# Last stage of a graph network block: scores in two halves, placed between the tiles of z, with maxima and exponentials by halves

**Trace summary.** One profiled execution on the slowest core, in us unless ns is written; L12 is line 12 of the kernel. 1 busy time (PEld: TensorE's weight loads), 2 busy tenths in 40 slices (PEclk: granted clock), 3 DMA queues, 4 the chain that ended last, 5 costly groups with the idle time before them and its releaser, 6 DMA issues.

```text
span 648.4 us, 9344 instructions
## 1 busy us (share of the span) xinstructions
PE 616.1 (95%) x3503; PEld 521.5 (80%) x3503; DVE 535.2 (83%) x508; ACT 426.7 (66%) x418; POOL 7.6 (1%) x17
## 2 busy tenths in 40 slices
PE   7887999998899999999999999999999999999897
PEld 5676888887867888888888888888888887996564
DVE  6996999998888888888888888888888885675774
ACT  5656888886757666776677667766776771361463
POOL 1000000000000000000000000000000000000000
PEclk9999999999999999999999999999999999999999
DMA  8993989897856999999999999999999994574000
GB/s 348 417 427 141 394 355 364 353 364 312 335 210 236 385 361 374 353 373 362 362 374 351 364 366 353 370 360 378 349 356 380 345 386 197 195 246 189 1 2 26
DMA packets 22496, 201.18 MB, mean 310 GB/s; under 512 B 2757, under 2 KB 3141, under 8 KB 7882
## 3 DMA queue, kind: packets, MB, share of 16 engines
q1 hardware_dynamic: 22474, 200.89, 79.9%
HBM read 200.48 MB, written 0.39 MB: 310 GB/s over the span
## 4 chain that ended last, share of the span: by engine, by line
PE 64%; DVE 18%; ACT 10%; issue 5%; DMA 2%; POOL 0%; ACTq 0%; SPq 0%; DVEq 0%
PE ps L1223 17%; PE ps L1224 17%; PE ps L1225 17%; DVE wlo L759 7%; ACT whi L451 7%; DVE wlo L817 3%; PE ps L1535 3%; DMA raw<-stream_d 2%; PE ps L1470 2%; PE ps L1642 1%; PE ps L1650 1%; PE ps L1659 1%; DVE yb L924 1%; PE ps L1278 1%; ACT whi L457 1%
## 5 line engine op out<-in xcount | busy, mean ns | idle before, releaser
L759 DVE TENSOR_TENSOR wlo<-raw,whi 128x3072 fp32r<-128x3072 f32 (+2 forms) x107 | 347.7, 3251 | 52.1 <-ACT whi L451 51.5
L451 ACT ACTIVATE whi<-raw 128x3072 fp32r<-128x3072 f32 (+2 forms) x107 | 287.5, 2688 | 58.5 <-PE ps L1225 58.5
L1223 PE MATMUL ps<-whi,xTh 128*128 128x512 f32 (+2 forms) x470 | 183.8, 391 | 4.3 <-DVE wlo L759 1.7
L1224 PE MATMUL ps<-wlo,xTh 128*128 128x512 f32 (+2 forms) x470 | 178.1, 379 | 0.0
L1225 PE MATMUL ps<-whi,xTl 128*128 128x512 f32 (+2 forms) x470 | 178.0, 379 | 0.0
L1223 PEld LDWEIGHTS ps<-whi,xTh 128*128 128x128 f32 x470 | 88.3, 188 | 22.6 <-DVE wlo L817 2.7
L1225 PEld LDWEIGHTS ps<-whi,xTl 128*128 128x128 f32 x470 | 88.3, 188 | 18.1
L1223 PE MATMUL ps<-whi,oTh 128*128 128x384 f32 x292 | 99.7, 341 | 2.8 <-DVE oTl L930 2.1
L1224 PEld LDWEIGHTS ps<-wlo,xTh 128*128 128x128 f32 x470 | 88.3, 188 | 15.9
L1224 PE MATMUL ps<-wlo,oTh 128*128 128x384 f32 x292 | 98.1, 336 | 0.0
L1225 PE MATMUL ps<-whi,oTl 128*128 128x384 f32 x292 | 98.1, 336 | 0.0
(11 more groups left out here) (273 smaller groups left out, 500.8 us busy)
## 6 DMA issues: line engine op xcount, KB each, us to landing
raw<-stream_d SPq DMA_DIRECT2D x111, 1536.0 KB, 8.4
raw<-stream_d SPq DMA_DIRECT2D x18, 768.0 KB, 12.2
hTs<-rows_d SPq DMA_DIRECT2D x4, 384.0 KB, 10.5
gqm<-rows_d SPq DMA_DIRECT2D x4, 384.0 KB, 11.0
raw<-stream_d SPq DMA_DIRECT2D x1, 1472.5 KB, 5.9
raw<-stream_d SPq DMA_DIRECT2D x1, 1280.0 KB, 7.1
pa<-rows_d SPq DMA_DIRECT2D x3, 384.0 KB, 11.7
gz<-rows_d SPq DMA_DIRECT2D x3, 384.0 KB, 12.0
```

The costliest lines, as they stand in the source:

```text
L451: nc.scalar.activation(whi[:, k % S, 0:n], raw[:, k % R, 0:n], ACT.Copy).then_inc(hi_ready, 1)
L759: V.tensor_tensor(wlo[:, k % S, 0:n], raw[:, k % R, 0:n], whi[:, k % S, 0:n].bitcast(F32), ALU.subtract).then_inc(lo_ready, 1)
L1223: mm(out, sh, wh, start=first, stop=False, skip_group_check=shared)
L1224: mm(out, sh, wl, start=False, stop=False, skip_group_check=shared)
```

**Starting point.**

| what | value |
|---|---|
| median of 3 runs | 650.1 us |
| the single runs | 649.92, 650.1, 1226.28 us |
| the profiled execution, its own time | 650.18 us |
| span of its trace | 648.4 us |
| TensorE matmul busy | 616.1 us (95%) |
| VectorE busy | 535.2 us (83%) |
| ScalarE busy | 426.7 us (66%) |

**Task.**

```python
# x: 128 x 768 after the layernorm; S, R, M, K = 8, 16, 64, 4; H, G = 32, 256
z = jnp.einsum('nd,sdr->nsr', xf, P)
scores = jnp.einsum('nsr,smr->nsm', z, C)
topv, topi = jax.lax.top_k(scores, K)
w = jax.nn.softmax(topv, axis=-1)
...
h = jax.nn.gelu(jnp.einsum('nsr,nskrh->nskh', z, W1g) + b1g)
yl = jnp.einsum('nskh,nskhr->nskr', h, W2g) + b2g
comb = jnp.einsum('nskr,nsk->nsr', yl, w).reshape(xf.shape[0], S * R)
out = jax.nn.gelu(comb @ G1 + g1b) @ G2 + g2b
```

**Modification.** The scores are computed in two halves of 256 columns, in banks 5 and 4. The matmuls of z are cut into two tiles ahead of the scores and four behind them. VectorE takes the maxima of the first four spaces after the first half of the scores and the others after the second; the subtraction of the maximum and the large exponential are two instructions each. VectorE's subtraction for the low part of z moves behind those subtractions, and ScalarE's copies into `z_ab` move behind the exponentials.

```diff
--- before.py
+++ after.py
@@ -153,7 +153,8 @@
         yT, k2 = hsb[:, 0, :], hsb[:, 1, :]
         wsm = qkv[:, 0:1024]
         zz, zTs = hsb[:, 1, 0:512], gqm[:, 256:384]
-        scs, se, ww = ps[:, 4, :], gz[:, 512:1024], gz[:, 1024:1536]
+        scs = (ps[:, 5, 0:256], ps[:, 4, 0:256])
+        se, ww = gz[:, 512:1024], gz[:, 1024:1536]
 
         def part_of(c, a, n):
 
@@ -714,16 +715,17 @@
             zz4 = zz.rearrange("p (s q r) -> p s q r", s=8, q=4)
             for q in (0, 2):
                 copy(zz4[:, :, q, :].bitcast(F32R), z3, zh_ready)
+            act.wait_ge(top_ready, 1)
+            nc.scalar.activation(t4, t4, ACT.Exp).then_inc(top_exp, 1)
+            for g in range(2):
+                act.wait_ge(se_ready, 1 + g)
+                nc.scalar.activation(se[:, 256 * g:256 * g + 256], se[:, 256 * g:256 * g + 256], ACT.Exp).then_inc(se_exp, 1)
             act.wait_ge(zz_out, 1)
             act.wait_ge(z_cleared, 1)
             for half in range(2):
                 r = slice(64 * half, 64 * half + 64)
                 copy(z_ab[r, :].rearrange("p (a j n) -> p a j n", a=4, j=2)[:, :, half, :],
                      ps[r, 1, :].rearrange("p (a n) -> p a n", a=4), z_ab_ready)
-            act.wait_ge(top_ready, 1)
-            nc.scalar.activation(t4, t4, ACT.Exp).then_inc(top_exp, 1)
-            act.wait_ge(se_ready, 1)
-            nc.scalar.activation(se, se, ACT.Exp).then_inc(se_exp, 1)
 
             def gelu(u, d):
 
@@ -1161,30 +1163,33 @@
             add_bias(2, 6)
             dve.wait_ge(zT_out, 1)
             V.tensor_copy(zTs, ps[:, 5, 0:P]).then_inc(zT_copied, 1)
-            zz4 = zz.rearrange("p (s q r) -> p s q r", s=8, q=4)
-            dve.wait_ge(zh_ready, 2)
-            V.tensor_tensor(zz4[:, :, 1, :], ps[:, 0, 0:P].rearrange("p (s r) -> p s r", r=16), zz4[:, :, 0, :],
-                            ALU.subtract).then_inc(zz_ready, 1)
-            dve.wait_ge(scores_out, 1)
-            for s in range(8):
-                ins = V.max(tv[:, 8 * s:8 * s + 8], scs[:, 64 * s:64 * s + 64])
+            for g in range(2):
+                dve.wait_ge(scores_out, 1 + g)
+                for s in range(4):
+                    ins = V.max(tv[:, 32 * g + 8 * s:32 * g + 8 * s + 8], scs[g][:, 64 * s:64 * s + 64])
             link(ins)
             v3 = tv.rearrange("p (s k) -> p s k", k=8)
             by_s = lambda t: t.rearrange("p (s m) -> p s m", m=64)
             V.tensor_tensor(t4.rearrange("p (s k) -> p s k", k=4), v3[:, :, 0:4], v3[:, :, 0:1].broadcast_to([P, 8, 4]),
                             ALU.subtract).then_inc(top_ready, 1)
-            V.tensor_tensor(by_s(se), by_s(scs), v3[:, :, 0:1].broadcast_to([P, 8, 64]), ALU.subtract).then_inc(se_ready, 1)
+            for g in range(2):
+                V.tensor_tensor(by_s(se[:, 256 * g:256 * g + 256]), by_s(scs[g]),
+                                v3[:, 4 * g:4 * g + 4, 0:1].broadcast_to([P, 4, 64]), ALU.subtract).then_inc(se_ready, 1)
+            zz4 = zz.rearrange("p (s q r) -> p s q r", s=8, q=4)
+            dve.wait_ge(zh_ready, 2)
+            V.tensor_tensor(zz4[:, :, 1, :], ps[:, 0, 0:P].rearrange("p (s r) -> p s r", r=16), zz4[:, :, 0, :],
+                            ALU.subtract).then_inc(zz_ready, 1)
             link(V.memset(v3[:, :, 4:8], 3e38))
             for g in range(2):
                 for s in range(4 * g, 4 * g + 4):
                     ins = V.match_replace(out=taken[:, 64 * s:64 * s + 64], in_to_replace=tv[:, 8 * s:8 * s + 8],
-                                          in_values=scs[:, 64 * s:64 * s + 64], imm_value=-3e38)
+                                          in_values=scs[g][:, 64 * (s - 4 * g):64 * (s - 4 * g) + 64], imm_value=-3e38)
                 link(ins)
                 if g == 0:
                     dve.wait_ge(top_exp, 1)
                     link(V.tensor_reduce(tden, t4.rearrange("p (s k) -> p s k", k=4), AX, ALU.add))
                     link(V.reciprocal(tden, tden))
-                    dve.wait_ge(se_exp, 1)
+                dve.wait_ge(se_exp, 1 + g)
                 gs = slice(256 * g, 256 * g + 256)
                 link(V.scalar_tensor_tensor(ww[:, gs], taken[:, gs], -3e38, se[:, gs], ALU.is_equal, ALU.mult))
                 link(V.tensor_tensor(by_s(ww[:, gs]), by_s(ww[:, gs]),
@@ -1621,11 +1626,17 @@
                     pe.wait_ge(xf_ready[t // 3], 2)
                 ins = mm(ps[:, 5, 0:P], PW[:, t * P:(t + 1) * P], xTf[:, t * P:(t + 1) * P], start=t == 0, stop=t == KD - 1)
             ins.then_inc(zT_out, 1)
-            for t in range(KD):
-                ins = mm(ps[:, 0, 0:P], xTf[:, t * P:(t + 1) * P], PW[:, t * P:(t + 1) * P], start=t == 0, stop=t == KD - 1)
-            ins.then_inc(z_out, 1)
+            def z_tiles(ts):
+
+                for t in ts:
+                    ins = mm(ps[:, 0, 0:P], xTf[:, t * P:(t + 1) * P], PW[:, t * P:(t + 1) * P], start=t == 0, stop=t == KD - 1)
+                return ins
+
+            z_tiles((0, 1))
             pe.wait_ge(zT_copied, 1)
-            mm(ps[:, 4, :], zTs, CB, start=True, stop=True).then_inc(scores_out, 1)
+            for g in range(2):
+                mm(scs[g], zTs, CB[:, 256 * g:256 * g + 256], start=True, stop=True).then_inc(scores_out, 1)
+            z_tiles((2, 3, 4, 5)).then_inc(z_out, 1)
             pe.wait_ge(zz_ready, 1)
             for p in range(4):
                 ins = nc.tensor.transpose(ps[:, 1, p * P:(p + 1) * P], zz[:, p * P:(p + 1) * P], ident[:])
```

**Forecast.** It took a short serial stretch with no engine full as the bound: VectorE's scores-to-weights chain beside the path from z to the hidden layer. 0.3 us reaches the loop: 650.1 - 0.3 = 649.8 us, between 649.0 and 650.6.

**After the run.** Run time stayed within half a per cent, up by 0.33%.

| | before | changed |
|---|---|---|
| median of 9 runs | 650.21 us | 652.92 us |
| lowest | 649.44 us | 649.18 us |
| profiled execution, its own time | 650.18 us | 649.18 us |
| span of its trace | 648.4 us | 647.3 us |

The ratio of the changed kernel to the one before is 1.0033, with a 95% interval of 1.0017 to 1.005: slower by 1.1 to 3.3 us. The forecast was 649.8 us (649.0 to 650.6).

The account below looks back on a forecast made before the run.

Parts of the forecast that it names:

- the low part of z: VectorE's subtraction, now inside the scores-to-weights chain: ends near 604.5 in place of 603.40, 1.1 us later, hidden layer following.
- VectorE's earlier chain: VectorE, scores to weights: about 0.95 us earlier, second half of the weights ready near 610.2; 0.3 us carried to the loop.
- The first spread matmul: TensorE, start of the loop: waits for ScalarE's copy of the first half, until about 611.35 in place of 611.56.
- the strongest way to slower: TensorE's clock falls after about 0.7 us of work between 603.5 and 606.5; 3.4 us of matmuls take twice as long, about 652.5 us.

Follow-up runs that it names:

- the repeated comparison: The changed kernel again, no edit, against the kernel before on the same chip (650.79 us): 652.76 us, ratio 1.0025 (1.0007 to 1.0043).

**Why the prediction was wrong: the schedule was right, the clock was not.**

**The main cause.** The change is slower because TensorE is left with only four transposes for 2.97 us, and behind that hole its granted clock can fall from 1.00 to 0.50 (from the level of 2.4 GHz to that of 1.2 GHz). How often it does is read from the mean clocks alone, since one of three traces caught it: 0.992 or lower in 12 of 19 executions of the changed kernel, and in none of ten with the hole filled. Low stretches far ahead of the stage lower the mean too, but in each of the five traces that have them they alone take it to 0.995 and no lower. In an execution of the changed kernel that took 653.17 us it was at the lower level from about 607.6 to 614.4 us, and the last stage took 48.24 us, against 45.26 us in the execution of 649.18 us, where the clock held: 2.98 us. With 17 filler matmuls in the hole the kernel took 650.37 us, against 652.76 us without them on the same chip. The kernel before with only ScalarE's copies moved behind the exponentials, which makes the hole 3.8 us long and has nothing else of the change, took 654.70 us against 650.99 us, with 6.8 us at half the clock in its trace, right behind the hole.

**The clean gain was right.** I forecast that 0.3 us of VectorE's earlier chain would be left. With the clock at 1.00 the stage took 45.26 us against 45.62 us before: 0.36 us. The terms, counted from the first matmul of z transposed: VectorE's replacement of the maxima starts after 4.78 us in place of 5.63, 0.85 us earlier (0.95 forecast); the low part of z ends 1.2 us later (1.1 forecast), and with it the hidden layer starts after 6.71 us in place of 5.50. The transposes of both halves of the weights then run back to back behind the fillers, and VectorE's first product of the loop starts after 12.19 us in place of 12.55. The first spread matmul (the loop's first, which reads the copied weights) moved by only 0.05 us (11.61 us in place of 11.66), where I had forecast 0.2 us (611.35 in place of 611.56); that the 0.3 us still came out close is in part luck.

**Moving ScalarE's copies behind the exponentials cost nothing** in the clean trace of the changed kernel: the exponentials end at 604.11 us, and the copies start at 604.61, when the transposes that they read are done. In the kernel before the same move alone delays the hidden layer, since the whole exponential ends later than the transposes there (607.24 against 605.22 us).

**The step that failed** is the one on the clock. I named its fall as the strongest way to slower, with a time of about 652.5 us. But I held it to be unlikely, because the clock had stayed at 1.00 in a stretch of 2.30 us with 0.68 us of work, and left it out of the time and of the range. That was one shorter stretch in one execution, and one execution can't say how often the clock holds. A longer one stood in the same trace, far from the change (the columns are stretch, length, busy PE, PEld, DVE, ACT, POOL, granted clock, DMA share, GB/s):

```profile
52.00:56.00 4.00, 1.10 (x10) 0.89 (x8) 3.86 (x9) 1.43 (x2) 0.00 (x0) 1.00 0.18 74
```

From 53.10 to 56.19 us TensorE had no matmul at all, and the clock stayed at 1.00 there and behind it. That would have argued even more strongly for a clock that holds, and it would have misled as well: the profiled execution of the changed kernel has the hole of 2.97 us and a clock of 1.00 behind it, while six of its nine timed executions have a mean clock of 0.992 or lower and take 651.79 to 655.37 us. So neither the length of a hole nor the work in it decides in a single execution; what the runs show is how often the mean clock is low.

**The price of the fall was near, in part by luck.** I had the hidden layer, the bias and the fillers (3.4 us) take twice as long, which on top of 649.8 us would be 653.2 us and not 652.5. In the traced execution the stage lost 2.98 us. The bias and the fillers took about twice as long, but the hidden layer only 1.53 us for 1.21, since the clock fell 0.7 us after it had started. And the 652.92 us measured are a median over executions with and without the fall, whose time ahead of the stage differs too.

**Why the fall costs so much here.** Before, TensorE had about 1.6 us to spare between the transposes of the first and of the second half of the weights (the first ended near 609.55, the second started at 611.17 us, when VectorE was ready). The change makes VectorE earlier and TensorE later, so that the hidden layer, the bias and the fillers are themselves on the chain. From the hidden layer to the first spread matmul the low clock makes 7.83 us of 4.90, with no slack to take it up. With TensorE's order alone changed, where 1.44 us of slack were left, the mean clocks were low too (0.992 or lower in eight of ten), but the kernel took 652.23 us against 650.79 us, of which its clean schedule explains 0.91 us. That the slack is what saved the rest wasn't traced.

**Not the time ahead of the stage.** The start of the stage wanders: in the eight traces it lies at 599.16 to 599.92 us where the clock was at 1.00 up to there, and at 600.21 to 601.14 us where it was low for 6.8 us in all near 44 to 68 us. That is a spread of 2 us between executions, but not an effect of the change: it is there with the hole filled (601.14 us, in an execution of 651.06 us) and with the order of before (601.05 us, in one of 651.20 us). In the first comparison only the profiled execution of the kernel before has its mean clock on record, so how much of those 2.7 us is this spread isn't known; in the repeated comparison, where both kernels have theirs, 2.0 us are left.

**Not the halves.** The kernel with everything in halves and the order of before took 650.58 us against 650.79 us, ratio 0.9996 (0.9978 to 1.0015).

The Trainium skill, "TensorE: Matmul & The Clock Gate", section "What's actually happening", says that the lower level is the default and that activity releases it. The traces agree in part: behind the hole the clock came back to 1.00 after 6.8 us of dense work. But it wasn't at the lower level wherever there was no activity: it stayed at 1.00 through a pause of 3.10 us, and it fell 0.7 us after work had begun again. Its section "Part 4: PE-mode transpose" says that a transpose doesn't count as busy in the same way as a matmul. No run here tells transposes from no work at all; the hole held 0.67 us of them, and in the execution of 653.17 us they didn't keep the clock up.

**What stays open.** The kernel before also has executions with a low mean clock (0.992 or lower in 6 of the 31 executions of the repeated comparison). No trace of one was taken, so whether its own hole of 1.95 us ever brings the clock down isn't known.

**What to carry to other kernels.**

When work is moved to where one chain gets shorter, look at what TensorE has to do while it waits. A hole that grew from 2.0 to 3.0 us cost 3.0 us in the execution here that shows it, eight times the 0.36 us that the new order gained. In the median the change cost 2.0 and 2.7 us, and 17 filler matmuls that nobody waits for took it away (650.37 us, against 650.79 us before the change). And a trace is of one execution: list the mean clock of every timed run, and trace one of a usual time too, before the schedule in the fastest is read as the kernel's.

**What the runs showed of the hardware that I had not expected.**

- The clock falls late and stays down long. In the 653.17 us execution the hole ended at 606.92 us, the clock fell about 0.7 us later, with TensorE fully busy again, and stayed at 0.50 for 6.8 us of dense work. With the hole of 3.8 us, it fell within 0.1 us of its end and stayed down for 6.8 us as well.
- The same kernel with the same hole of 2.97 us kept its clock in two of three traced executions (stages of 45.26 and 45.25 us) and lost it in the third (48.24 us).
- A pause of 3.1 us without a single matmul, near 54 us, left the clock at 1.00 in three traces (the kernel before, the first of the changed kernel, and the one with TensorE's order alone changed).
- Low stretches also occur far from the change. The trace of the changed kernel that was run again has 0.70, 0.87, 0.83 and 0.74 in windows of 4 us from 44, 48, 60 and 64 us; the traces with the fillers, with the halves alone and with ScalarE's order alone have them too, the one of 653.17 us has 0.55 and 0.59 in the windows from 44 and 48 us, and the other three traces have none. They lower the mean clock whatever the last stage does.
